# Sorted edges of a graph network in padded buckets: padding to 128 edges in place of 256, and sums stored by tile

### What is the reference?

```python
# layers 0 and 1, per edge
w   = relu(edge_attr_48 @ w1 + b1) @ w2 + b2          # weights of the edge
msg = einsum(node[dst], w, rhat)                      # 28 or 16 numbers
out = segment_sum(msg, src, N) / max(count, 1)        # mean by source node, then a batch norm
# the second convolution, per edge
m   = silu(einsum('ei,ej,ijh->eh', h[dst], edge_attr_8, W_msg_tp))
agg = segment_sum(m, src, N)                          # then the update of the nodes
```

### What was edited?

`UNIT` becomes 1 and so `GU`, the units of a group, 4. A bucket is padded to a multiple of 128 edges; `G`, which is computed from the number of units, becomes 808, and with the unchanged rule for `K` that gives `K` 101 and `CH` 8. The matmul of each tile starts and ends its own accumulation, a group's sums are 4 blocks of 128 rows in place of 2, and the stores, the loads `part<-sums` and the matmuls of `reduce_units` follow `GU`. The four tiles of a group are loaded by one DMA in place of two. Some scratch is shared or made smaller (`lnt`, `iota_b`, `zb`).

```diff
-UNIT = 2
+UNIT = 1
 GROUP = 4
 GU = GROUP // UNIT
...
-    assert UNIT == 2 and LAST >= P and B <= P
+    assert LAST >= P and B <= P
...
-            pad = sbs("pad", [P, 2, REC], F32)
+            pad = sbs("pad", [P, UNIT, REC], F32)
...
-                    link(nc.vector.tensor_scalar(nb[:, 4:5], nb[:, 0:1], 0.5, None, ALU.mult))
+                    link(nc.vector.tensor_scalar(nb[:, 4:5], nb[:, 0:1], 1.0 / UNIT, None, ALU.mult))
...
-                    of_group = sh.rec_d[bass.ds(index(n, 5), 1)].rearrange("o u p (j f) -> u p (o j) f", f=REC)
-                    for u in range(GU):
-                        sp.dma_start(recs[:, slot, u * UNIT:(u + 1) * UNIT, :],
-                                     of_group[u, :, :, layer * SMALL:layer * SMALL + READ]).then_inc(rec_in[slot], 16)
+                    of_group = sh.rec_d[bass.ds(index(n, 5), 1)].rearrange("o u p f -> p (o u) f")
+                    sp.dma_start(recs[:, slot], of_group[:, :, layer * SMALL:layer * SMALL + READ])\
+                      .then_inc(rec_in[slot], 16)
...
-                    act.wait_ge(rec_in[slot], used(n, 3, 16 * GU))
+                    act.wait_ge(rec_in[slot], used(n, 3, 16))
...
-                    pe.wait_ge(rec_in[slot], used(n, 1, 16 * GU))
+                    pe.wait_ge(rec_in[slot], used(n, 1, 16))
```

More of the change, by code:

```diff
@@ L173, in gnn @@
             base_lo = sbs("base_lo", [B, C], FP16)
-            iota_b = sbs("iota_b", [P, P], F32)
             spread = sbs("spread", [B, B, P], BF16)
@@ L186, in write_pads @@
                 nc.gpsimd.indirect_dma_start(
-                    out=rec_d.rearrange("g u p (j f) -> (g u p j) f", f=2 * REC),
+                    out=rec_d.rearrange("g u p (j f) -> (g u p j) f", f=UNIT * REC),
                     out_offset=bass.IndirectOffsetOnAxis(ap=pad_to[:, b:b + 1], axis=0),
@@ L198, in gnn @@
                 lnv = sbp("lnv", [B, LOCAL], F32)
-                lnt = sbp("lnt", [B, LOCAL, NS], F32)
                 rows1 = sbp("rows1", [1, rows.shape[1]], F32)
@@ L202, in gnn @@
                 pick = sbp("pick", [P, 2 * P], BF16)
-                zb = sbp("zb", [P, 512], BF16)
+                zb = sbp("zb", [P, 448], BF16)
                 tri = sbp("tri", [P, P], F32)
@@ L251, in _ @@
                     nc.gpsimd.iota(iota_p[:, :], pattern=[[1, P]], base=0, channel_multiplier=0,
-                                   allow_small_or_imprecise_dtypes=True)
-                    nc.gpsimd.iota(iota_b[:, :], pattern=[[1, P]], base=0, channel_multiplier=0,
                                    allow_small_or_imprecise_dtypes=True)
@@ L372, in table_a @@
                         dve.wait_ge(x_in, 16)
-                        ln_before(link, x_sb, h_sb, lnv, lnt, sq_ready)
+                        ln_before(link, x_sb, h_sb, lnv, srci[0:B, 0:LOCAL * NS].bitcast(F32)
+                                  .rearrange("b (l f) -> b l f", f=NS), sq_ready)
                     def table_b():
@@ L411, in _ @@
                     for s in range(4):
-                        nc.vector.tensor_scalar(eq[:, s, :], bucket[:, :], iota_b[:, s:s + 1], None,
+                        nc.vector.tensor_scalar(eq[:, s, :], bucket[:, :], iota_p[:, s:s + 1], None,
                                                 ALU.is_equal).then_inc(eq_ready, 1)
@@ L421, in _ @@
                                     dve.wait_ge(eq_used, 4 * i + s - 3)
-                                    nc.vector.tensor_scalar(eq[:, s, :], bucket[:, :], iota_b[:, bass.ds(4 * i + s, 1)],
+                                    nc.vector.tensor_scalar(eq[:, s, :], bucket[:, :], iota_p[:, bass.ds(4 * i + s, 1)],
                                                             None, ALU.is_equal).then_inc(eq_ready, 1)
@@ L691, in compare @@
                         c, w = sum(chunks[:n]), chunks[n]
-                        nc.vector.tensor_scalar(eq[:, s, 0:w], bucket[:, c:c + w], iota_b[:, bass.ds(b, 1)], None,
+                        nc.vector.tensor_scalar(eq[:, s, 0:w], bucket[:, c:c + w], iota_p[:, bass.ds(b, 1)], None,
                                                 ALU.is_equal).then_inc(eq_ready, 1)
```

### What does the profiler show before the change?

How to read it: one execution, slowest core, us unless ns; L and a number is a source line. 1 busy time by engine, 2 the same in 40 slices (tenths; PEclk the granted TensorE clock), 3 DMA queues, 4 the chain that set the end, 5 groups by cost and what they waited for, 6 DMA issues and landing times. The chain is left out here.

```text
span 17808.2 us, 278833 instructions
## 1 busy us (share of the span) xinstructions
PE 12813.9 (72%) x66958; PEld 9647.9 (54%) x66958; DVE 9818.6 (55%) x20096; ACT 6540.2 (37%) x20075; POOL 12603.0 (71%) x13236
## 2 busy tenths in 40 slices
PE   5777777766899999999799999999963333333335
PEld 3555555554666666666466666666643333333332
DVE  7554444444566666666366666666634444444443
ACT  0222222222566666666366666666620000000000
POOL 3777777777777777777377777777737777777772
PEclk7555555555666666666666666666655555555555
DMA  1222222222333333333622222222262222222225
GB/s 62 81 84 86 86 86 86 86 86 77 54 53 53 52 53 53 53 53 53 84 50 50 49 50 50 50 50 50 50 65 61 61 61 61 61 61 61 61 60 50
DMA packets 2041412, 1109.15 MB, mean 62 GB/s; under 512 B 1738942, under 2 KB 1912400, under 8 KB 2037648
## 3 DMA queue, kind: packets, MB, share of 16 engines
q0 software_dynamic: 474288, 561.20, 16.2%
q1 hardware_dynamic: 1567044, 547.00, 14.2%
HBM read 755.67 MB, written 351.12 MB: 62 GB/s over the span
## 5 line engine op out<-in xcount | busy, mean ns | idle before, releaser
L982 POOL DMA_INDIRECT xs_c<-table,at_c x6656 | 6282.7, 944 | 2326.9 <-issue 1991.3
L1060 PE MATMUL ps<-w_part_c,hid_c 97*128 97x320 bf16 x19968 | 4657.5, 408 | 632.4 <-DVE prod_c L1107 602.2
L1316 POOL DMA_INDIRECT ys<-table,at x3328 | 3164.9, 951 | 1256.1 <-issue 898.1
L627 POOL DMA_INDIRECT rec_sorted<-rec,to x3125 | 3027.1, 969 | 1049.5 <-issue 945.1
L1060 PEld LDWEIGHTS ps<-w_part_c,hid_c 97*128 97x128 bf16 x19968 | 2495.5, 130 | 2195.1 <-DVE prod_c L1107 684.2
L1107 DVE TENSOR_TENSOR prod_c<-ps,xs_c 128x640 f32<-128x640 f32 x3328 | 2606.5, 820 | 1611.7 <-DMA xs_c<-table,at_c 1274.3
L1359 PE MATMUL ps<-msg,owns 128*128 128x16 f32 x6656 | 1558.9, 375 | 2680.6 <-ACT sums_sb L1343 2643.6
L1359 PEld LDWEIGHTS ps<-msg,owns 128*128 128x128 f32 x6656 | 1481.9, 328 | 2758.5 <-ACT sums_sb L1343 1392.1
L1072 PEld LDWEIGHTS ps<-msg_c,owns_c 128*128 128x128 f32 x13312 | 2362.7, 261 | 410.2 <-DVE msg_c L1122 124.5
L1115 DVE TENSOR_REDUCE msg_c<-prod_c 128x40 f32<-128x640 f32 (+1 forms) x3328 | 2555.5, 810 | 0.0
L1072 PE MATMUL ps<-msg_c,owns_c 128*128 128x29 f32 (+1 forms) x13312 | 2271.4, 314 | 145.6 <-DVE msg_c L1122 90.1
(11 more groups left out here) (230 smaller groups left out, 10477.8 us busy)
## 6 DMA issues: line engine op xcount, KB each, us to landing
recs_c<-rec_sorted SPq DMA_DIRECT2D x3328, 85.0 KB
xs_c<-table,at_c POOLq DMA_INDIRECT x6656
in<-in_ea SPq DMA_DIRECT2D x125, 600.0 KB
ys<-table,at POOLq DMA_INDIRECT x3328
rec_sorted<-rec,to POOLq DMA_INDIRECT x3125
part<-sums SPq DMA_DIRECT2D x16, 1664.0 KB
sums<-sums_c SPq DMA_DIRECT2D x832, 29.0 KB
part<-sums SPq DMA_DIRECT2D x8, 3016.0 KB
```

The source lines that it names most:

```text
L627: nc.gpsimd.indirect_dma_start(out=rec_rows, out_offset=bass.IndirectOffsetOnAxis(ap=to[:, s, k:k + 1], axis=0), in_=rec[:, s, k, :], in_o ...
L982: nc.gpsimd.indirect_dma_start(out=xs[:, slot, t, :], out_offset=None, in_=tab_d, in_offset=bass.IndirectOffsetOnAxis(ap=at[:, slot, t:t + ...
L1060: last = nc.tensor.matmul(ps[:, 2 + t, 0:320], hid[:, n[1] % 2, t, part // 2, :], w_part[:, part, :], start=(part == 0), stop=(part == 2))
L1316: nc.gpsimd.indirect_dma_start(out=ys[:, slot, t, :], out_offset=None, in_=tab_d, in_offset=bass.IndirectOffsetOnAxis(ap=at[:, slot, t:t + ...
```

### How long did it take before?

| | |
|---|---|
| median of three runs | 17,806.18 us |
| the profiled execution: time, span | 17,808.2 us |
| busy: PE, DVE, ACT, POOL | 72%, 55%, 37%, 71% |
| layer 0 pass: first and last `hid` activation (L1010) | 4,495.2 and 8,644.8 us |
| layer 1 pass: the same | 8,886.0 and 13,089.9 us |
| last pass: first and last gather (L1316) | 13,305.5 and 17,526.0 us |
| sums of layer 0 added by bucket (L787), matmuls | 8,682.1 to 8,825.6 us, 256 records |
| sums of layer 1 added by bucket | 13,117.2 to 13,198.8 us, 128 records |
| sums of the last pass added by bucket | 17,552.5 to 17,632.6 us, 128 records |
| loads of the sums (L778) | 8 of 3,016 KB, 16 of 1,664 KB |

### Did it help?

Slower: a run takes 17.3% more time than it did.

The changed kernel takes 20,883.96 us (median of four runs, 20,879.35 to 20,886.58) against 17,807.06 us before (now the median of four runs too): a ratio of 1.1729, 95% interval 1.1712 to 1.1745, or 3,077 us more. The profiled execution took 20,879.35 us, its span is 20,877.6 us.

What follows compares the result with a forecast made beforehand. It took the passes as bound by GpSimd's gathers and the adding by bucket as bound by its loads. Gathers -356 us and one-engine loads +7300 us gave 17,806 + 6,944 = 24,750 us, range 20,500 to 25,300.

Steps and rivals of the forecast that it cites:

- The passes gain the gathers of 24 groups: Gathers in the three GpSimd-bound passes: 832 groups become 808, 24 groups of four gathers fewer per pass, saving 356 us.
- Wider sum copies and stores fit into idle time: Sum copies and stores in the passes: they grow wider but were claimed to add no time.
- Twice the bytes cost about 300 us in these stages, were the engines kept: Load-bound adding by bucket: bytes grow by 1.94, which alone would give back about 300 us.
- One engine for 101 partitions, read from the tiny packets: Sum loads: tiny packets read as one completion per engine, 13 for 104 partitions; prime 101 leaves one engine.
- A row on a lone engine takes what a row took on one of 13: Sum loads: 2.25 us a row, 4.5 us at twice the length; three stages 7660 us against 354, +7300 us.
- a limit that the 13 engines share: Sum loads, uncertainty in size: a lone engine might run at twice the rate, ending near 20,900 us; no separate chance given.

### Why the prediction missed the size, and had the cause

**The main cause.** Padding to 128 edges makes 808 groups of four tiles, whose largest divisor up to 128 is 101, a prime. The sums are therefore loaded by DMAs of 101 partitions, and such a DMA runs on a single DMA engine, where the 104 partitions of before ran on 13: a load of 101 leaves one tiny packet and keeps 0.06 of the 16 engines busy, one of 104 left 13 and kept 0.81 busy. The three stages that add the sums by bucket wait for those loads and grow from 358 to 3838 us. With only the load cut into 96 and 5 partitions the changed kernel takes 17,739 us beside 17,841 for the kernel before, and with only the load of the old kernel cut into 103 and 1 the old kernel takes 19,459 us.

**The passes gain the gathers of 24 groups: right, a little small.** The forecast was 356 us (119, 119 and 117 in the three passes); the passes lost 410 us (116, 143 and 151). Only a part of the surplus belongs to the change. Compare the two kernels with cut loads, 96 + 5 in the changed one and 103 + 1 in the old one, which ran on one chip: their passes take 4052 + 4132 + 4241 = 12,425 us and 4168 + 4277 + 4367 = 12,812 us, so the change saves 387 us (116, 145 and 126). The 24 to 26 us more in layer 1 are there both times. They go with waits of the gathers for the node numbers (`at_c`, made by ScalarE from the records): over that pass 59 and 54 us in the two kernels padded to 256 edges, 30 and 23 us in the two padded to 128. In the kernel before 50 of its 59 us fall in the last 150 us of the pass, where ScalarE waits 75 us for loads of records; in the changed kernel it waits 24 us for them there. Why those loads come late at the end of that pass stays open. The 34 us more in the last pass shrink to 9 on one chip and are not put down to the change.

**Wider sum copies and stores fit into idle time: right.** No pass grew.

**Twice the bytes cost about 300 us in these stages, were the engines kept: right.** With 96 and 5 partitions, on up to 16 engines in place of 13, they take 641 us against 358, +283.

**One engine for 101 partitions, read from the tiny packets: right.** A tiny packet (under 512 B) was read as the completion of one engine. The reading held in every shape tried: 101 partitions left one to a load, 103 + 1 partitions left 2 to a pair of loads, 94 + 7 left 9, 116 left 4, 102 left 6, 96 + 5 left 21. The Trainium skill ("DMA: Bandwidth & Descriptors", section "Why a DMA increments its semaphore by 16 and not by 1") states the rule of the largest divisor up to 16; these runs agree with it for every one of these sizes.

**A row on a lone engine takes what a row took on one of 13: wrong, and this is the step that failed.** The forecast gave the lone engine the 2.25 us a row that an engine of 13 took, doubled for the doubled row, and so 7660 us for the three stages. Measured: a chunk of 101 rows lands every 223.6 us, 2.21 us for a row of twice the length; the stages take 3838 us. So the added time of these stages was 3480 us and not 7300, and the total 20,884 us and not 24,750. The 13 GB/s of each of the 13 engines was not what an engine can carry on these loads; alone it carries 26.8. The DMA views of the loads of layer 0's sums, 8,682 to 8,809 us of the kernel before and 8,770 to 10,340 us of the changed one (packets and MB, then the share of 16 engines, so 12.9 engines and 1.0):

```profile
DMA packets 1524, 21.30 MB, mean 168 GB/s; under 512 B 90, under 2 KB 90, under 8 KB 90
...
q1 hardware_dynamic: 1522, 21.26, 80.6%
```

```profile
DMA packets 2840, 42.06 MB, mean 27 GB/s; under 512 B 8, under 2 KB 8, under 8 KB 8
...
q1 hardware_dynamic: 2836, 41.99, 6.3%
```

The forecast did name, as what could be otherwise, a limit that the 13 engines share, with a lone engine at twice the rate and an end near 20,900 us. That is where the kernel ended; what makes the engines share was not found. A row of the trace of before spoke for it: at the start of that kernel, 16 engines load the sources and edge vectors at 438 GB/s in several slices of equal rate, 27 each. The DMA view of its first 16 us (the first load has left its 16 tiny packets; the jumps of the later slices are more than the steady rate and are not read):

```profile
GB/s 0 0 0 0 250 219 31 344 281 438 438 438 438 438 375 563 1156 94 0 1219 281 0 469 938 94 0 1219 281 0 562 844 94 0 1219 281 0 562 844 94 0
DMA packets 256, 5.80 MB, mean 363 GB/s; under 512 B 16, under 2 KB 16, under 8 KB 16
```

From that row the rate of a lone engine would have been estimated at 27 GB/s and the three stages at (48.0 + 2 x 26.5 MB) / 27 GB/s = 3740 us. On these loads the rate measured with many engines was only a lower bound for one engine, and the likeliest case should have been taken from the fastest row of an engine, not from the row that looked most alike.

### What carries over to other kernels?

A size that is computed as "the largest divisor that fits" may turn prime when something upstream changes, and the loads of 101 and of 103 partitions ran on one engine: look at the factors of every outer size after a change of tiling, and cut off a remainder (96 + 5) where they are poor. Count the tiny packets that a load leaves: in every shape tried here they were its engines, and the profile of the kernel before already had two cases of the rule (13 for 104 partitions, 10 for 100). Saving 3% of the work in three passes was worth 102 us, 0.6%, once the load was mended, because 283 of the 387 us that the passes then gained on that chip went back into adding up twice as many sums.

### What did the runs show of the hardware that was not expected?

The rate of these loads did not grow in step with the engines. In the stage of layer 0, all loads reading about 48 MB of sums (24.7 in the kernel before) from DRAM, with the share of engine time that was busy beside it:

| engines | stretch of the first stage | GB/s | DMA share x 16 | GB/s per busy engine |
|---|---|---|---|---|
| 1 (101 partitions) | 8,770 to 10,340 us | 27 | 1.0 | 26.8 |
| 2 and 7 (94 and 7) | 8,640 to 9,300 us | 54 | 2.3 | 23 |
| 4 (116) | 8,640 to 9,100 us | 90 | 3.7 | 24 |
| 6 (102) | 8,656 to 9,030 us | 110 | 5.2 | 21 |
| 13 (104) | 8,682 to 8,809 us | 168 | 12.9 | 13 |
| 16 and 5 (96 and 5) | 8,581 to 8,820 us | 172 | 13.5 | 13 |

The share of each line, from the DMA views of those stretches (those of 1 and 13 engines stand in the part on the prediction), for 94 + 7, 116, 102 and 96 + 5 partitions in this order:

```profile
q1 hardware_dynamic: 2440, 35.43, 14.5%
```

```profile
q1 hardware_dynamic: 2823, 41.53, 23.4%
```

```profile
q1 hardware_dynamic: 2809, 41.08, 32.5%
```

```profile
q1 hardware_dynamic: 2910, 41.03, 84.2%
```

An engine's rate falls by half between 1 and 13 engines, and is no lower in the last line: with 96 and 5 partitions many slices of the stage stand near 213 GB/s, again 13.3 for each of 16. Yet 16 engines loading inputs got 27 each. Nor does the length of the rows set it in these runs: at layer 1's sums, with rows of 16.4 KB in the kernel before and of 32.8 KB with 96 and 5 partitions, the views give 159 and 173 GB/s on 11.8 and 13.5 busy engines, 13 each, as with the 29.7 and 59.4 KB of layer 0. What does, where the sums lie in DRAM for one, was not tried and stays open.
